# The FFN's first weights: split while tokens are made, kept in device memory, loaded as attention ends; the last batch without projections for a next one

## The chip, the cores and the metric

The kernel is one program on one core of a Trainium2 chip. It is written engine by engine: TensorE (PE), VectorE (DVE), ScalarE (ACT), GpSimd (POOL) and SyncE (SP) each run a list of their own and meet at semaphores. The metric is the device time of one execution in microseconds (us), lower is better.

## What is computed

One transformer block with early fusion, for 8 batches:

```python
h = _L0_tok_ref(x, freq_bands, W)                  # sin and cos of 6 bands, then 512 x 6912 by 6912 x 192
h = jnp.concatenate([h, txt], axis=1)              # 544 rows of 192
h = h + _L0_attn_ref(_layernorm(h), w_qkv, w_o)    # 12 heads of 64
h = h + _L0_ffn_ref(_layernorm(h), phi, w1, b1, w2, b2)

# inside _L0_ffn_ref (soft mixture of experts: E = 4 experts, S = 256 slots each, H = 768)
logits = einsum('bnd,esd->bnes', x, phi)
dispatch = softmax(logits, axis=1); combine = softmax(logits over E*S)
slots = einsum('bnd,bnes->besd', x, dispatch)
h = gelu(einsum('besd,edh->besh', slots, w1) + b1)
y = einsum('besh,ehd->besd', h, w2) + b2
out = einsum('besd,bnes->bnd', y, combine)
```

All data is float32. Where products run on TensorE in its faster float32r form, an operand is split first: a high half (the value rounded to float32r) and a low half (the value less the high half); the products of the halves are summed.

## The kernel before

The program has three phases, one after another, each in a block of its own; at the end of a block all five engines wait for each other. The rows h (8 batches of 5 tiles of 128 or 32 rows by 192) stay in SBUF throughout.

**Token phase** (`tok_phase`, 0 to about 576 us). The input channels come in 5 chunks of 128 partitions, and each chunk has 3 pairs of frequency bands, so a batch has 15 units. For a unit VectorE makes the turns (`tok_shifted` L210, `tok_whole` L213, `tok_turn` L221, `tok_absturn` L226), ScalarE their sines (L259, L262; L266 in the last chunk) and TensorE multiplies them by the token weights (L322). Turns and sines have 3 buffers each, so VectorE may be some units ahead of ScalarE, and ScalarE of TensorE. ScalarE copies a finished batch to h (L275). GpSimd makes a few constants at the start, and near the end the low halves of attention's weights (`at_w0l` L183, `at_w1l` L186).

**Attention** (`attn_phase`, to about 1736 us). The order on TensorE, ScalarE and VectorE is written out by hand in ATTN_ORDER, one list per engine for one batch. In it `Qp.m` is the projection of q (m = 0) or k (m = 1) for a pair p of heads (L865), `Sn.i` the scores of head n, query tile i, `Tn.i` the transposes of the probabilities, `Pn.t` their product with v, `Yn` the output projection, and `V` the projection of v. `R0` and `R1` transpose the normalised rows of the NEXT batch (L829), and `Q0.0`, `Q0.1` project its first pair of heads. They stand among the last two heads' steps. Scores and projections take turns in two PSUM slots, transposes in two PSUM banks. SyncE copies each pair's projections into stacked operands (`stack`, 14 DMAs, L612 to L621), in the order of pairs 1 to 5 and then 0 for the next batch. In the last batch too, R0, R1, Q0.0 and Q0.1 and the copies of pair 0 were done; nobody read what they gave.

**FFN** (`ffn_phase`, to the end). TensorE transposes the normalised rows (`TR`, L1341), and ScalarE and VectorE write the halves (L1151, L1228). Meanwhile SyncE loads phi, w1, the biases and w2. ScalarE makes the high halves of phi and w1 (L1157 to L1161), VectorE the low ones (L1235 to L1241), and GpSimd then clears the last tile of `ff_logit` and `ff_comb` (L1136, L1137), in which phi and w1 had been staged. Only then does the loop over 8 batches run as in its later rounds; `ff_order` gives its order (L is logits, H the first expert product, O the output).

Of the kernel before, what the change touches and what calls it, by code (L numbers as in the profile page):

```python
# [24 lines left out]
P = 128  # L25
# [57 lines left out]
class Lead:  # L83


    def __init__(self, nc, ctx, sem, h, rows):
        def sb(name, shape, dt=F32):
            return ctx.enter_context(nc.sbuf_tensor(name, shape, dt))
        self.rows = rows
        self.x0h, self.x0l, self.x1s = (sb(n, [P, N], F32R) for n in ("at_x0h", "at_x0l", "at_x1s"))  # L90
# [15 lines left out]
def tok_phase(nc, sem, h, lead, aps):  # L106

    x_d, w_d, f_d, txt_d, w0_d, w1_d = aps
# [7 lines left out]
    with ExitStack() as ctx:  # L116
# [11 lines left out]
        stage = sb("at_stage", [P, W3])  # L128
        acc = [ctx.enter_context(nc.psum_tensor(f"tok_acc{t}", [P, 512], F32)) for t in range(4)]
# [43 lines left out]
        def _(pool):  # L173
# [6 lines left out]
                               pattern=[[-1, P]], channel_multiplier=1).then_inc(rows.ident_ok, 1)  # L180

# [269 lines left out]
def attn_order(engine):  # L451


    names = {"Q": "QK", "P": "PV", "R": "TR"}
    steps = []
    for token in ATTN_ORDER[engine].split():
        name = token.rstrip("0123456789.")
        steps.append((names.get(name, name), *(int(i) for i in token[len(name):].split("."))))
    return steps


def attn_phase(nc, sem, h, lead, wo_d):

    steps, act_steps, dve_steps = (attn_order(engine) for engine in ("tensor", "scalar", "vector"))
    slot_of = {s: i for i, s in enumerate(x for x in steps if x[0] in ("TR", "QK", "S", "Y"))}
    bank_of = {s: i for i, s in enumerate(x for x in steps if x[0] in ("T", "Y"))}
    slot_users = list(slot_of)
    PRO = [("TR", 0), ("TR", 1), ("QK", 0, 0), ("QK", 0, 1)]
    qk_index = {s: i for i, s in enumerate(x for x in steps if x[0] == "QK")}
    NSLOT, NBANK = len(slot_of), len(bank_of)  # L470
    with ExitStack() as ctx:
# [7 lines left out]
        w0h, w0l, w1h, w1l = lead.w0h, lead.w0l, lead.w1h, lead.w1l  # L479
        wo = sb("at_wo", [P, NH, D])  # L480
# [25 lines left out]
        slot_full = Tally(sem("at_slot_full"), NSLOT)  # L506
        bank_full = Tally(sem("at_bank_full"), NBANK)
# [35 lines left out]
        def full_wait(eng, it, step):  # L543
            if ahead(it):
                eng.wait_ge(pro_full, PRO.index(step) + 1)
            else:
                slot_full.wait(eng, it, slot_of[step] + 1)
# [13 lines left out]
        def slot_view(k, tq, width):  # L561
            return slots[k % 2][0:tq, :, 0:width]
# [9 lines left out]
        def wait_slot_free(eng, b, k):  # L572

            for back in range(1, NSLOT + 1):
                if (k - back) % NSLOT % 2 == k % 2:
                    break
# [915 lines left out]
```

## Time and profile before

| | |
|---|---|
| median of 3 runs | 2471.61 us (2471.46 to 2472.91) |
| the profiled execution's own time | 2472.48 us |
| its span, first to last instruction | 2470.7 us |
| mean granted TensorE clock | 0.991 of full speed |
| busy: TensorE, VectorE, ScalarE, GpSimd | 95%, 71%, 59%, 10% of the span |

A span has idle stretches on the busiest engine too; the page's line of waits gives an engine's idle time just before a group of instructions, with the instruction that ended it. "PEclk" is the clock that TensorE was granted, 1.00 for 2.4 GHz and 0.50 for 1.2 GHz. Durations of TensorE instructions overlap, so its rate is read from starts.

### The profile page before, as it was taken

Reading aid. Unit: us, or ns where it says so; the run is one execution under the profiler, and the core shown is the slowest. Engines: PE = TensorE matmul, PEld = TensorE weight load, DVE = VectorE, ACT = ScalarE, POOL = GpSimd, SP = SyncE. Lnnn points to the kernel's source line nnn. Section 1 sums busy time; section 2 is a strip of 40 time slices with the busy share of each in tenths; the row PEclk is TensorE's granted clock in tenths of the full one; section 3 lists DMA queues with packets and bytes.
Section 4 is the critical chain, followed back from the end, with each engine's and each line's share of the span. In section 5 each row is a group of like instructions: output and inputs, shape, how many; then the busy total and the mean of one; then the engine's idle time right before and its main releaser. Section 6 shows DMA issues by size and latency. Waiting matters only on the chain. (4 is left out here: it accounts for less than half of the span.)

```text
span 2470.7 us, 44102 instructions
## 1 busy us (share of the span) xinstructions
PE 2337.3 (95%) x15832; PEld 2193.6 (89%) x15832; DVE 1748.1 (71%) x3195; ACT 1445.6 (59%) x2966; POOL 248.0 (10%) x370
## 2 busy tenths in 40 slices
PE   8999999997999999999999999999599999999999
PEld 8999999997998989899898889989497798789788
DVE  8998888894777878777877877787536535644643
ACT  4444443453777877777777778777535435434542
POOL 0000000011120111111111111111101001000100
PEclk9999999998999999999999999999799999999999
DMA  3000000002223223232222222222300000000000
GB/s 147 22 17 21 17 17 21 17 20 66 65 53 70 50 68 70 47 71 52 66 57 68 63 52 66 57 61 65 119 3 5 7 7 0 7 7 0 7 7 7
DMA packets 67951, 101.42 MB, mean 41 GB/s; under 512 B 24944, under 2 KB 29552, under 8 KB 66544
## 3 DMA queue, kind: packets, MB, share of 16 engines
q1 hardware_dynamic: 67824, 99.73, 15.8%
q8 instruction: 79, 1.29, 0.2%
q14 instruction: 48, 0.39, 0.1%
HBM read 26.49 MB, written 3.34 MB: 12 GB/s over the span
## 5 line engine op out<-in xcount | busy, mean ns | idle before, releaser
L322 PE MATMUL tok_acc<-tok_w,tok_feat 128*128 128x192 f32 x3456 | 564.7, 327 | 10.2 <-ACT tok_feat L259 10.2
L322 PEld LDWEIGHTS tok_acc<-tok_w,tok_feat 128*128 128x128 f32 x3456 | 563.0, 190 | 11.5 <-issue 10.4
L700 ACT ACTIVATE at_pt_h<-at_bank 128x512 fp32r<-128x512 f32 (+2 forms) x576 | 303.4, 542 | 103.9 <-PE at_bank L904 65.1
L778 DVE TENSOR_REDUCE at_negmax<-at_slot 128x1 f32<-128x544 f32 (+1 forms) x432 | 308.5, 717 | 64.8 <-PE at_slot L883 49.9
L785 DVE TENSOR_TENSOR at_pt_l<-at_bank,at_pt_h 128x512 fp32r<-128x512 f32 (+1 forms) x432 | 281.1, 655 | 78.9 <-ACT at_pt_h L700 75.2
L904 PE MATMUL at_bank<-ident,at_prob 128*128 128x128 f32 (+1 forms) x1920 | 289.0, 274 | 25.8 <-DVE at_pt_h L785 16.1
L693 ACT ACTIVATE at_prob<-at_slot,at_negmax 128x544 f32<-128x544 f32 x384 | 272.2, 709 | 44.6 <-DVE at_negmax L778 41.3
L916 PE MATMUL at_o<-at_pt_h,at_v_s 128*128 128x272 f32 x960 | 264.6, 309 | 0.0
L904 PEld LDWEIGHTS at_bank<-ident,at_prob 128*128 128x128 f32 (+1 forms) x1920 | 210.3, 131 | 54.9 <-issue 44.6
L657 POOL TENSOR_TENSOR h<-at_scaled,h 128x192 f32<-128x192 f32 (+1 forms) x288 | 162.6, 593 | 944.7 <-issue 944.7
L882 PE MATMUL at_slot<-at_k_s,at_q_s 128*128 128x272 f32 x768 | 227.8, 316 | 26.6 <-ACT at_prob L693 16.9
L259 ACT ACTIVATE tok_feat<-tok_turn 128x1024 f32<-128x1024 f32 x96 | 101.6, 1058 | 228.1 <-PE tok_acc L322 203.3
L883 PE MATMUL at_slot<-at_k_z,at_q_s 128*128 128x272 f32 x768 | 206.9, 288 | 0.0
L919 PE MATMUL at_o<-at_pt_l,at_v_s 128*128 128x272 f32 x768 | 204.4, 288 | 0.0
L221 DVE SCALAR_TENSOR_TENSOR tok_turn<-tok_x,tok_freq,tok_whole 128x512 f32<-128x512 f32 x240 | 174.6, 769 | 41.9 <-ACT tok_feat L262 20.8
L882 PEld LDWEIGHTS at_slot<-at_k_s,at_q_s 128*128 128x128 f32 x768 | 144.9, 189 | 37.8 <-ACT at_prob L693 25.0
L916 PEld LDWEIGHTS at_o<-at_pt_h,at_v_s 128*128 128x128 f32 x960 | 174.4, 188 | 4.0 <-DVE at_pt_h L785 1.3
L936 PE MATMUL at_slot<-at_wo,at_o_s 128*128 128x192 f32 x768 | 142.6, 329 | 6.4 <-ACT at_o_s L704 6.4
L883 PEld LDWEIGHTS at_slot<-at_k_z,at_q_s 128*128 128x128 f32 x768 | 145.3, 189 | 0.0
L919 PEld LDWEIGHTS at_o<-at_pt_l,at_v_s 128*128 128x128 f32 x768 | 145.1, 189 | 0.0
L1304 DVE TENSOR_TENSOR ff_y<-ff_slot,ff_b 128x192 f32<-128x192 f32 x64 | 19.9, 353 | 172.4 <-PE ff_slot L1414 172.4
L1207 ACT ACTIVATE ff_hid<-ff_slot,ff_b 128x256 f32<-128x256 f32 x192 | 73.5, 481 | 111.0 <-PE ff_slot L1333 111.0
(187 smaller groups left out, 4660.5 us busy)
## 6 DMA issues: line engine op xcount, KB each, us to landing
at_k_s<-at_qk_h SPq DMA_DIRECT2D x196, 136.0 KB, 2.4
at_q_s<-at_qk_h SPq DMA_DIRECT2D x98, 136.0 KB, 2.4
at_q_s<-at_q_l SPq DMA_DIRECT2D x98, 136.0 KB, 2.4
at_k_z<-at_k_l SPq DMA_DIRECT2D x98, 136.0 KB, 2.4
tok_x<-in_x_dram SPq DMA_DIRECT2D x40, 256.0 KB, 2.6
tok_w<-in_w_tok_dram SPq DMA_DIRECT2D x4, 1152.0 KB, 9.4
out_dram<-h SPq DMA_DIRECT2D x8, 384.0 KB, 2.7
at_stage<-in_w_qkv_dram SPq DMA_DIRECT2D x2, 1152.0 KB, 11.2
```

Source lines behind the costliest of these rows:

```text
L221: dve.scalar_tensor_tensor(turn[:, s, jj, :], x[:, c, :], freq[:, j:j + 1], whole[:, jj, :], ALU.mult, ALU.subtract).then_inc(turn_ok.sem, 1)
L322: last = pe.matmul(acc[t][:, 0:D], feat[:, s, kind, jj, t * P:(t + 1) * P], w[:, k, :], start=(k == 0), stop=(k == NKU - 1))
L657: pool.tensor_tensor(row, scaled[0:TQ[t], n % 2, t - 2, :], row, ALU.add).then_inc(pool_added.sem, 1)
L693: act.activation(dst.rearrange("p (a n) -> p a n", a=2), slot_view(slot_of[step], tq, HALF), ACT.Exp, bias=negmax[0:tq, n, i:i + 1], accum ...
L700: last = act.activation(dst, src, ACT.Copy)
L778: dve.tensor_reduce(negmax[0:tq, n, i:i + 1], slot_view(slot_of[step], tq, HALF), AXXY, ALU.max, negate=True).then_inc(max_ok.sem, 1)
L785: last = dve.tensor_tensor(dst, src, high.bitcast(F32), ALU.subtract)
L882: pe.matmul(slot[0:tq, a, 0:HALF], q_s[:, par, e, q], k_s[:, par, e, k], start=True, stop=False)
L883: last = pe.matmul(slot[0:tq, a, 0:HALF], q_s[:, par, e, q], k_z[:, par, e, k], start=False, stop=True)
L904: last = pe.transpose(bank[0:kw, t * P:(t + 1) * P], prob[:, n % 2, t, (i - 1) * P:(i - 1) * P + kw], ident[:, :])
L916: last = pe.matmul(o_ps[:, a, 0:HALF], v_s[:, t, n, :], pt_h[:, t, q], start=(t == 0), stop=(t == NTILE - 1))
L919: last = pe.matmul(o_ps[:, a, 0:HALF], v_s[:, t, n, :], pt_l[:, t, q], start=False, stop=False)
```

## The change

1. **Splitting early.** Right after its constants in the token phase GpSimd takes phi and w1 in 8 pieces of 128 x 1024. Each piece is loaded into `kept_part`, rounded into `kept_part_h`, subtracted into `kept_part_l`, and both parts are written to six tensors in device memory (`kept_...`). The next piece is loaded when both writes have landed.
2. **Loading at attention's end.** Behind the last stacking that is still done, SyncE loads the six tensors into the SBUF that attention's rows and weights had held, and into room of their own for phi's first halves. The FFN's own loads of phi and w1, its splits, and GpSimd's wait for them are gone. TensorE waits for `ff_phi_in` ahead of the logits and for `ff_w1_in` ahead of the first expert product. `ff_b2` is loaded in two parts.
3. **The last batch** leaves out R0, R1, Q0.0, Q0.1 and the stacking of pair 0. For this the lists are laid out as one program of (step, batch), and slots and banks are numbered over all batches. The second projection ahead of batch 0 no longer waits for `at_proj_l` of the first.

Core of the diff:

```diff
@@ Lead, tok_phase
+        self.kept = {n: nc.dram_tensor(n, (P, w), F32R, kind="Internal").ap() for n, w in
+                     (("kept_phi0h", ES), ("kept_phi0l", ES), ("kept_phi1s", ES),
+                      ("kept_w0h", NE * FH), ("kept_w0l", NE * FH), ("kept_w1s", NE * FH))}
...
+            pieces = [(phi0_d, "phi0", 0), (phi1_d, "phi1", 0)]
+            pieces += [(src, name, c) for src, name in ((w1a_d, "w0"), (w1b_d, "w1")) for c in range(0, NE * FH, ES)]
+            for i, (src, name, c) in enumerate(pieces):
+                cols = slice(c, c + ES)
+                if i:
+                    pool.wait_ge(lead.kept_ok, 32 * i)
+                pool.dma_start(part[:, :], src[:, cols]).then_inc(part_in, 16)
+                pool.wait_ge(part_in, 16 * (i + 1))
+                pool.tensor_copy(part_h[:, :], part[:, :]).then_inc(part_done, 1)
+                pool.wait_ge(part_done, 2 * i + 1)
+                pool.tensor_tensor(part_l[:, :], part[:, :], part_h[:, :].bitcast(F32),
+                                   ALU.subtract).then_inc(part_done, 1)
...
+                for dst, piece in dsts:
+                    pool.dma_start(dst, piece).then_inc(lead.kept_ok, 16)
@@ attn_program
+    return [(step, b + off) for b in range(-1, NB) for step, off in steps
+            if 0 <= b + off < NB and not (b + off == NB - 1 and (step[0] == "TR" or step[:2] == ("QK", 0)))]
@@ attn_phase, SyncE
-                    stack(b, p)
-
-            sp.wait_ge(stacked[0].sem, (NB + 1) * stacked[0].per)
+                    if (b, p) != (NB - 1, 0):
+                        stack(b, p)
+
+            sp.wait_ge(lead.kept_ok, 32 * 8)
+            for dst, name, done in ((lead.phi0h, "phi0h", lead.phi_in), (lead.phi0l, "phi0l", lead.phi_in),
+                                    (lead.phi1s, "phi1s", lead.phi_in), (lead.e0h, "w0h", lead.w1_in),
+                                    (lead.e0l, "w0l", lead.w1_in), (lead.e1s, "w1s", lead.w1_in)):
...
+                sp.dma_start(dst.bitcast(F32), lead.kept["kept_" + name].bitcast(F32)).then_inc(done, 16)
@@ attn_phase, TensorE
-                        elif PRO.index(step) == 3:
-                            proj_l.wait(pe, b, qk_index[step])
@@ ffn_phase
-            sp.dma_start(stage_phi0, phi0_d).then_inc(phi_in, 16)
-            sp.dma_start(stage_phi1, phi1_d).then_inc(phi_in, 16)
-            sp.dma_start(stage_w0, w1a_d).then_inc(w1_in, 16)
-            sp.dma_start(stage_w1, w1b_d).then_inc(w1_in, 16)
...
-            pool.wait_ge(w1_in, 32)
-            pool.wait_ge(w_lo, 4)
-            pool.memset(logit[:, NTILE - 1, :], 0.0).then_inc(w_lo, 1)
-            pool.memset(comb[:, NTILE - 1, :], 0.0).then_inc(w_lo, 1)
+            pool.memset(logit[:, NTILE - 1, :], 0.0).then_inc(const_ok, 1)
+            pool.memset(comb[:, NTILE - 1, :], 0.0).then_inc(const_ok, 1)
...
-            act.wait_ge(w_lo, 6)
-            act.wait_ge(b_in, 32)
+            act.wait_ge(const_ok, 4)
+            act.wait_ge(b_in, 48)
...
-            pe.wait_ge(w_lo, 2)
+            pe.wait_ge(lead.phi_in, 48)
```

On GpSimd, at the start of the token phase, the constants were followed by attention's low halves (L183, L186):

```order
L177 MEMSET hn 128x256
L179 ISA [waits ident_ok]
L179 AFFINE_SELECT ident<-ident 128x128
L183 TENSOR_TENSOR at_w0l<-at_stage,at_w0h 128x2304 [waits at_w_hi]
L186 TENSOR_TENSOR at_w1l<-at_stage,at_w1h 128x2304 [waits at_w_hi]
```

Now the first of 8 pieces stands there, and the next begins behind its two writes:

```order
L193 AFFINE_SELECT ident<-ident 128x128
L202 DMA kept_part<-in_phi_dram 128x1024
L204 CAST kept_part_h<-kept_part 128x1024 [waits kept_part_in]
L206 TENSOR_TENSOR kept_part_l<-kept_part,kept_part_h 128x1024 [waits kept_part_done]
L216 DMA kept_phi0h<-kept_part_h 128x1024 [waits kept_part_done]
L216 DMA kept_phi0l<-kept_part_l 128x1024
L202 DMA kept_part<-in_phi_dram 128x1024 [waits kept_ok]
```

Five instructions a piece, three of them DMAs that GpSimd issues, are ahead of the low halves of attention's weights.

On VectorE, at the start of the FFN, the splits stood between the rows' halves and the loop:

```order
L1228 TENSOR_TENSOR ff_rows_or_low<-ff_slot,ff_rows_or_low 128x544 [waits ff_tr_h,ff_const]
L1228 TENSOR_TENSOR ff_rows_or_low<-ff_slot,ff_rows_or_low 128x544 [waits ff_tr_h]
L1235 TENSOR_TENSOR ff_phi0l<-ff_logit,ff_phi0h 128x1024 [waits ff_w_hi]
L1236 TENSOR_TENSOR ff_phi1s<-ff_logit,ff_phi1s 64x1024
L1239 TENSOR_TENSOR ff_w0l<-ff_logit,ff_w0h 128x3072 [waits ff_w_hi]
L1241 TENSOR_TENSOR ff_w1s<-ff_comb,ff_w1s 64x3072
L1245 UNCONDITIONAL_BRANCH [waits ff_b_in]
L1245 ISA
L1254 TENSOR_REDUCE ff_nmh<-ff_slot 128x1 [waits ff_full]
```

Now the loop follows the rows' halves:

```order
L1259 TENSOR_TENSOR ff_rows_or_low<-ff_slot,ff_rows_or_low 128x544 [waits ff_tr_h,ff_const]
L1259 TENSOR_TENSOR ff_rows_or_low<-ff_slot,ff_rows_or_low 128x544 [waits ff_tr_h]
L1266 UNCONDITIONAL_BRANCH [waits ff_b_in]
L1266 ISA
L1275 TENSOR_REDUCE ff_nmh<-ff_slot 128x1 [waits ff_full]
```

The four splits and the wait for their high halves are gone; the wait for the biases has stayed.

On TensorE, among the steps of the last two heads in the last batch, step T10.1 was followed by the ten matmuls of Q0.0. Of these the last five stand here, then T10.2 (`at_bank<-ident`) and the first of the scores S11.1 (`at_k_s`, `at_k_z`):

```order
L865 MATMUL at_slot<-at_x0h,at_w0h 128x272
L865 MATMUL at_slot<-at_x0l,at_w0h 128x272
L865 MATMUL at_slot<-at_x0h,at_w0l 128x272
L865 MATMUL at_slot<-at_x1s,at_w1h 128x272
L865 MATMUL at_slot<-at_x1s,at_w1l 128x272
L904 MATMUL at_bank<-ident,at_prob 128x128 [waits at_ptr_l,at_exp_ok]
L904 MATMUL at_bank<-ident,at_prob 128x128 x3
L882 MATMUL at_slot<-at_k_s,at_q_s 128x272 [waits at_exp_ok]
L883 MATMUL at_slot<-at_k_z,at_q_s 128x272
```

Now T10.1, T10.2 and S11.1 follow each other:

```order
L952 MATMUL at_bank<-ident,at_prob 128x128 [waits at_scaled_ok,at_exp_ok]
L952 MATMUL at_bank<-ident,at_prob 128x128 x3
L952 MATMUL at_bank<-ident,at_prob 128x128 [waits at_ptr_l,at_exp_ok]
L952 MATMUL at_bank<-ident,at_prob 128x128 x3
L930 MATMUL at_slot<-at_k_s,at_q_s 128x272 [waits at_added,at_scaled_ok]
L931 MATMUL at_slot<-at_k_z,at_q_s 128x272
```

The ten matmuls of Q0.0 have gone from between T10.1 and T10.2; T10.2 waits for the same semaphores as before.

## Rows read from the trace of the kernel before

**Rows 1.** Stretches at the FFN start: busy by engine, PEclk, DMA share, GB/s.

```profile
1738.41:1746.11 7.70, 0.00 (x0) 0.01 (x1) 3.61 (x4) 2.62 (x3) 0.00 (x0) 0.50 1.03 433
1746.11:1750.54 4.43, 4.43 (x10) 3.48 (x11) 0.00 (x0) 1.84 (x1) 0.00 (x0) 0.50 1.06 434
...
1753.18:1765.39 12.21, 0.01 (x2) 0.04 (x2) 8.01 (x5) 3.28 (x5) 1.84 (x2) 0.69 0.06 27
1765.39:1771.50 6.11, 6.01 (x18) 3.90 (x19) 4.64 (x10) 4.46 (x10) 0.00 (x0) 0.51 0.00 0
...
1746.11:1850.83 104.72, 88.89 (x529) 77.00 (x529) 49.66 (x98) 46.43 (x87) 8.48 (x7) 0.91 0.08 34
1850.83:1938.78 87.95, 83.75 (x530) 73.86 (x529) 43.46 (x97) 39.84 (x84) 6.63 (x5) 1.00 0.02 5
```

**Rows 2.** VectorE and GpSimd at the FFN start: start, duration, line, tiles.

```profile
1739.10 0.72 DVE L1228 TENSOR_TENSOR ff_rows_or_low<-ff_slot,ff_rows_or_low 128x544 fp32r<-128x544 f32 x1 [0.26 <-ACT ff_rows_or_low L1151]
...
1757.55 3.36 DVE L1241 TENSOR_TENSOR ff_w1s<-ff_comb,ff_w1s 64x3072 fp32r<-64x3072 f32 x1
...
1761.92 0.95 POOL L1137 MEMSET ff_comb<- 128x1024 f32 x1
```

**Rows 3.** Last stacking issue of pair 5 on SyncE; a 512 KB load's landing.

```profile
1693.21 1.24 SPq L621 DMA_DIRECT2D at_k_z<-at_k_l  x2
...
ff_logit<-in_phi_dram SPq DMA_DIRECT2D x2, 512.0 KB, 4.0
```

**Rows 4.** Timeline of TensorE and VectorE in attention's last 25 us.

```profile
1711.64 0.71 PE L829 MATMUL at_slot<-ident,hn 128*128 128x128 f32 x5
...
1713.92 0.36 PE L865 MATMUL at_slot<-at_x0h,at_w0h 128*128 128x272 f32 x1
...
1715.36 0.63 PE L904 MATMUL at_bank<-ident,at_prob 128*128 128x128 f32 x4
...
1725.35 0.60 PE L904 MATMUL at_bank<-ident,at_prob 128*128 128x128 f32 x4
...
1715.00 0.21 DVE L785 TENSOR_TENSOR at_pt_h<-at_bank,at_pt_h 32x64 fp32r<-32x64 f32 x1
...
1724.23 0.69 DVE L785 TENSOR_TENSOR at_pt_l<-at_bank,at_pt_h 128x512 fp32r<-128x512 f32 x1 [1.56 <-ACT at_pt_h L700]
```

**Rows 5.** Token phase, batches 0 to 2: VectorE's turns, ScalarE's sine and copy out.

```profile
71.36 1.41 DVE L221 SCALAR_TENSOR_TENSOR tok_turn<-tok_x,tok_freq,tok_whole 128x512 f32<-128x512 f32 x2
...
136.50 1.42 DVE L221 SCALAR_TENSOR_TENSOR tok_turn<-tok_x,tok_freq,tok_whole 128x512 f32<-128x512 f32 x2
...
81.79 0.97 ACT L275 ACTIVATE h<-tok_acc 128x192 f32 x4
...
147.63 1.06 ACT L259 ACTIVATE tok_feat<-tok_turn 128x1024 f32<-128x1024 f32 x1 [1.46 <-DVE tok_turn L221]
...
152.13 0.97 ACT L275 ACTIVATE h<-tok_acc 128x192 f32 x4
```

**Rows 6.** GpSimd's low half of attention's weights, and VectorE meanwhile.

```profile
506.93 5.42 POOL L183 TENSOR_TENSOR at_w0l<-at_stage,at_w0h 128x2304 fp32r<-128x2304 f32 x1 [505.13 <-ACT at_w0h L285]
...
506.59 6.32 DVE L221 SCALAR_TENSOR_TENSOR tok_turn<-tok_x,tok_freq,tok_whole 128x512 f32<-128x512 f32 x2
...
535.67 5.79 DVE L210 TENSOR_SCALAR tok_shifted<-tok_x,tok_freq 128x512 f32<-128x512 f32 x2
```

**Rows 7.** One-input GpSimd instructions in the FFN, and VectorE beside them.

```profile
2049.51 3.26 POOL L1060 TENSOR_SCALAR ff_disp<-ff_disp,ff_rd 128x544 f32<-128x544 f32 x2 [9.07 <-DVE ff_rd L1054]
...
2051.15 0.99 DVE L1060 TENSOR_SCALAR ff_disp<-ff_disp,ff_rd 128x544 f32<-128x544 f32 x1
```

**Rows 8.** Attention's start: TensorE, SyncE's issues, and the clock.

```profile
580.24 0.59 PE L865 MATMUL at_slot<-at_x0h,at_w0h 128*128 128x272 f32 x1 [1.47 <-DVE at_q_l L771]
...
585.27 2.52 SPq L617 DMA_DIRECT2D at_k_s<-at_qk_h  x4
...
580.00:582.00 2.00, 1.76 (x8) 1.76 (x9) 0.19 (x1) 0.00 (x0) 1.71 (x3) 0.53 0.77 273
```

More of the change, by code:

```diff
@@ L479, in attn_phase @@
         w0h, w0l, w1h, w1l = lead.w0h, lead.w0l, lead.w1h, lead.w1l
+        lead.phi0h, lead.phi0l = (sb(n, [P, ES], F32R) for n in ("ff_phi0h", "ff_phi0l"))
         wo = sb("at_wo", [P, NH, D])
@@ L546, in full_wait, with bank_wait, slot_at @@
             else:
-                slot_full.wait(eng, it, slot_of[step] + 1)
+                eng.wait_ge(slot_full, slot_of[step, it] - 1)
+        def bank_wait(eng, it, step):
+            eng.wait_ge(bank_full, bank_of[step, it] + 1)
+        def slot_at(it, step):
+            return slots[slot_of[step, it] % 2]
         def transposed(low, k, i):
@@ L570, in v_rows, with wait_slot_free @@
             return [slice(0, P)] if t < NTILE - 1 else [slice(0, NT), slice(NT, 2 * NT)]
[L572 to L576, printed above, removed]
-            unit = slot_users[(k - back) % NSLOT]
+        def wait_slot_free(eng, b, step):
+            unit, it = slot_users[slot_of[step, b] - 2]
             kind = unit[0]
+            if kind == "Y":
+                scaled_ok.wait(eng, it, 2 * unit[1] + 1)
             tally, count = {
@@ L664, in _, with run @@
             proj_h.start(act, 2)
-            def run(order, b):
-                for step in order:
+            def run(order):
+                for step, b in order:
                     kind = step[0]
@@ L697, in run @@
                         n, i = step[1:]
-                        bank_full.wait(act, b, bank_of[step] + 1)
-                        for dst, src in transposed(False, bank_of[step], i):
+                        bank_wait(act, b, step)
+                        for dst, src in transposed(False, bank_of[step, b], i):
                             last = act.activation(dst, src, ACT.Copy)
@@ L723, in run @@
                                 last.then_inc(scaled_ok.sem, 1)
-            run(PRO[2:], -1)
+            run([(step, -1) for step in PRO[2:]])
             act.wait_ge(zero_ok, 9)
-            for b in range(NB):
-                run(act_steps, b)
+            run(act_steps)
         @block.vector
@@ L735, in _, with run @@
             proj_l.start(dve, 2)
-            def run(order, b):
-                for step in order:
+            def run(order):
+                for step, b in order:
                     kind = step[0]
@@ L770, in run @@
                         low = (k_l if m else q_l)[:, :].rearrange("p (a n) -> p a n", a=2)
-                        dve.scalar_tensor_tensor(low, slot_view(slot_of[step], P, HALF), (1.0 if m else 0.125),
+                        dve.scalar_tensor_tensor(low, slot_view(b, step, P, HALF), (1.0 if m else 0.125),
                                                  qk_h[:, m, :].rearrange("p (a n) -> p a n", a=2).bitcast(F32),
@@ L938, in run @@
                                 last.then_inc(done, 1)
-                        last.then_inc(bank_full.sem, 1)
+                        last.then_inc(bank_full, 1)
             pe.wait_ge(lead.w_lo, 2)
-            run(PRO[2:], -1)
+            run([(step, -1) for step in PRO[2:]])
             pe.wait_ge(zero_ok, 9)
             pe.wait_ge(wo_in, 16)
-            for b in range(NB):
-                run(steps, b)
+            run(steps)
 def ffn_order():
```

169 lines of the change are left out of this document (85 added, 84 removed).

## Prediction

> **What bounds the kernel now.** I read the page first: TensorE is busy for 95% of the span, so time is won only where it idles or works at half clock, and lost wherever a feeder falls behind it. The page's slices show one poor slice, where the FFN starts. The windows there [rows 1] are the main view. TensorE does nothing from 1738.41 to 1746.11 and from 1753.18 to 1765.39, and between and behind these idle times it runs at a granted clock of 0.50 for 4.43 us and of 0.51 for 6.11 us. The first FFN batch, from its first logits to the next batch's, takes 104.72 us and the second 87.95. The timeline [rows 2] shows what it waited for: the normalised rows were split by 1739.82, but VectorE's split of w1 ended at 1760.91 and GpSimd's clearing of the stage at 1762.87.
>
> The second place to read is the token phase, since there the change puts new work on GpSimd. TensorE is fed there by VectorE, through ScalarE [rows 5]. VectorE needs 136.50 - 71.36 = 65.1 us for the 15 units of a batch. TensorE needs 152.13 - 81.79 = 70.3 us, read from the copies that end its batches. So VectorE gains 5.2 us a batch, starting from almost nothing.
>
> **The change, part by part.**
>
> *FFN start.* The logits may begin once the rows' low half is done, at 1739.82 [rows 2], in place of 1746.11 [rows 1]: 6.3 us less a handover of 0.1 gives 6.2. The first batch then lacks the stall inside: 104.72 - 87.95 = 16.8 us [rows 1]. TensorE still arrives there after a pause and with its clock at 0.50, so one stretch of half clock stays. By the two stretches seen it lasts 4.43 to 6.11 us, and costs half of that; I take 2.6. Together -20.4 us, between -20.0 and -20.8. Biases now are first in SyncE's queue, ahead of w2, and 512 KB took 4.0 us to land [rows 3]; VectorE needs them only after the first logits, so I cost this wait at nothing. Its cover is those 4 us, from the barrier to the end of the row halves, and the logits behind them.
>
> *Are the loads in time?* SyncE issued pair 5's last stacking at 1693.21 for 1.24 us [rows 3]; the six loads come right behind. They are 3 x 512 KB and 3 x 1536 KB, 6.3 MB. At the 433 GB/s of such loads [rows 1] that is 14.5 us, so they land near 1712, over 20 us ahead of need. Nothing is queued behind them on SyncE but the FFN's start, since pair 0 isn't stacked any more. I cost them at nothing; if they came only after the barrier, they would cost about 14 us.
>
> *Attention's end.* TensorE loses 10 transposes and 20 matmuls. Five transposes are recorded with 0.7 us, and ten matmuls take 1715.36 - 1713.92 = 1.4 us [rows 4], together 4.2 us. But T10.2 needed VectorE's low half, which ended at 1715.21; it began at 1715.36. T11.3 needed the one that ended at 1724.92 and began at 1725.35. So the projections mostly filled a wait that stays. What is saved is R1's 0.7 or a little less, the two remainders of 0.15 and 0.4, and something from a lighter ScalarE and VectorE: I take 1.5 us, within 0 and 4.2.
>
> *Attention's start.* The second projection no longer waits 1.47 us [rows 8]. Scores wait for SyncE's stacking, and its queue issued the copies of k only at 585.27, behind those of q, when k had been projected. So nothing is gained.
>
> *The splits on GpSimd.* The trace has this contention, elsewhere. While GpSimd subtracted 2304 columns from two SBUF inputs for 5.42 us [rows 6], two turns of VectorE took 6.32 us; undisturbed, 1.41 [rows 5]. VectorE lost 4.9 us. The second such time two shorter instructions took 5.79 us. So a piece's subtraction, of 1024 columns, costs VectorE 4.9 x 1024 / 2304 = 2.2 us. For the rounding there is no row. Below stands nothing. Above stands the whole duration of a one-input instruction: 3.26 / 2 us for 544 columns [rows 7], so 3.1 us for 1024. The same rows show that VectorE's instruction beside it was late by only 0.99 - 0.50 = 0.5 us; scaled to 1024 columns that is 0.95. I take this, as it is the only effect seen: 3.15 us a piece, 25 us for eight, bounds 2.2 and 5.3.
>
> How much reaches TensorE depends on VectorE's lead. The first turn of batch 1 is done at 72.77 and a sine takes 1.06 [rows 5], so its features could be ready at 73.9, where TensorE comes for them at about 81.5: a lead of 7.6 us. For batch 2 it is 136.50 + 1.42 + 1.06 + 0.1 = 139.1 against 151.8: 12.7 us. A piece takes about 15 us: three issues of 0.6 as on SyncE, a load of 4.0 [rows 3], 3.2 for the two instructions, two writes of together 1 MB for 4.0 + 1.2 (the second 512 KB at 433 GB/s, [rows 1]), and small waits. I put the first rounding at 7 us. By batch 1's first features (73.9 + 5 x 3.15 = 89.7, when the sixth piece has begun) six pieces have struck: 18.9 - 7.6 = 11.3 us late. By batch 2's first, all eight: 25.2 - 12.7 = 12.5 us late. Later the lead only grows, so TensorE is **12.5 us** late for good. It will also wait in small portions; the clock stood at 0.53 after short waits at attention's start [rows 8]. For that I add 1 us, between 0 and 6.
>
> *Sum.* -20.4 - 1.5 + 12.5 + 1 = -8.4 us. The profiled execution took 2472.48 us, 1.8 more than its span, and 0.9 more than the median of the runs; set against the median, 2471.61 - 8.4 = **2463.2 us**.
>
> **The rivals.** Without any loss in the token phase the time would be 2471.6 - 21.9 = 2449.7 us. Each rival is this plus its loss.
>
> *The splits are hidden.* If GpSimd's DMAs are slow, the pieces spread out. With 25 us a piece only six or seven strike before batch 2, and the loss is 5 to 9 us. With 40 us a piece a batch sees 1.75 of them, 5.5 us, which VectorE's gain of 5.2 us a batch takes up. With the rounding free, it is 8 x 2.2 - 12.7 = 4.9 us. Time 2450 to 2458. For it: no row shows a DMA issued by GpSimd, and VectorE is busy nearly all the time. Against it: loads of that size landed in 4 us. The Trainium skill ("SBUF — State Buffer", section "SBUF: two separate sides") has a rule for this: GpSimd can't write the descriptors of its own DMAs while VectorE is in a two-port mode. No row here can show it.
>
> *The gain is eaten up.* Pieces that come faster (12 us each: all eight before batch 1's features, 25.2 - 7.6 = 17.6 us), or a rounding that holds VectorE for 1.5 to 2.5 us, or some stretches of half clock at 2.2 to 3.1 us each. Loss 17 to 26.8, time 2467 to 2476.5, no measurable change. For it: all these are one step from rows; against: each must go the bad way.
>
> *Slower.* One mechanism: the rounding locks VectorE for its whole recorded time, 3.1 us. Then a piece costs 5.3 us, TensorE is late by 42.4 - 12.7 = 29.7 us, and the time is about 2480. It turns the sign at 4.2 us a piece, and is measurable from 4.8. For it: the two-input instruction held VectorE for nine tenths of its duration [rows 6]. Against it: the late instruction of [rows 7]. The Trainium skill ("SBUF — State Buffer", section "Who interferes with whom") speaks for this rival: VectorE and GpSimd share a port pair that one of them holds for a whole instruction, when VectorE has two SBUF inputs or a two-port mode and GpSimd reads. The trace agrees for the two-input instruction and has less than that beside the one-input one.
>
> **How the numbers follow.** My forecast (a token loss of 8 to 17 us, time 2458 to 2466.7) gets 0.46, hidden splits 0.22, the gain eaten up 0.20, slower 0.12. 0.2% is 4.9 us, about what a measurement can tell here. The first two are faster by more than that: 0.68; the third is the same: 0.20; the fourth slower: 0.12. The range 2450 to 2476 leaves out the slower case and little else. The forecast's own range is 2458 to 2467.
>
> **What would show it.** First logits 3.4 us behind the FFN's transposes, no idle time of 12 us in the first batch, and a batch of about 90.5 us in place of 104.72. The six loads landed by about 1725, 13 us later than above, as all of attention is. Attention's end 1.5 us closer to its start. In the token phase, turns or shifts of VectorE with extra time of about 2.2 and 0.95 us, eight times each, within the first 125 us; TensorE waiting for sines late in batch 0 and at the start of batch 1, 12 to 14 us in all; the first copy out near 93 in place of 81.79. I am wrong if VectorE isn't late beside the rounding or is late by its full duration, or if pieces come much slower than every 15 us.

## The result, and the profile after

The changed kernel took 2466.23 us in the median of 20 runs (2463.72 to 2467.93), the kernel before 2472.30 us in the 20 runs beside them (2470.55 to 2474.53). The ratio is 0.9975, with a 95% interval of 0.9968 to 0.9982: faster by 6.1 us, or 0.25%. The forecast was 2463.2 us, 8.4 us faster.

The span of the profiled execution fell from 2470.7 to 2463.8 us. Events that both traces have divide these 6.9 us:

| event | before | after | shift | share of this stretch |
|---|---|---|---|---|
| TensorE starts attention | 577.28 | 593.25 | +15.97 | +16.0, token phase |
| GpSimd's fifth last addition to h | 1700.08 | 1717.02 | +16.94 | +1.0, most of attention |
| GpSimd's last addition to h | 1734.26 | 1749.66 | +15.40 | -1.5, attention's last 33 us |
| TensorE starts the FFN's transposes | 1736.61 | 1752.02 | +15.41 | 0 |
| first batch goes out | 1851.74 | 1845.96 | -5.78 | -21.2, FFN start and first batch |
| last batch goes out | 2467.41 | 2460.53 | -6.88 | -1.1, seven further batches |

So the FFN gave somewhat more than forecast (21.2 against 20.4 us), attention's end what was forecast, and the token phase took more (16.0 against 13.5 us). The +1.0 us of "most of attention" can't be told from scatter: the same stretch, from TensorE's start to the fifth last addition, took 1121.95 to 1125.21 us in the traces of the eleven experiments and 1122.80 before, and two traces of one kernel (e2 and e11) differ in it by 1.8 us. The last two shares are steadier: attention's last stretch took 32.64 to 32.67 us in each of the eleven traces with the short last batch, and 34.17 and 34.18 in the two without it; the seven further FFN batches took 615.2 to 615.5 us in each trace with the new FFN, and 616.3 to 616.4 in the three with the old one.

**FFN start.** The windows of the changed kernel from its transposes on answer to [rows 1]. They give the stretch, its length, each engine's busy time with instructions, and then the clock, DMA share and GB/s.

```profile
1752.02:1754.93 2.91, 1.35 (x10) 1.04 (x10) 1.36 (x2) 1.24 (x2) 1.62 (x2) 0.69 0.70 185
1754.93:1759.80 4.87, 4.87 (x12) 3.85 (x13) 1.22 (x3) 2.49 (x4) 0.00 (x0) 0.50 0.92 352
1759.80:1765.00 5.20, 4.66 (x21) 3.12 (x20) 4.16 (x9) 4.05 (x9) 0.00 (x0) 0.99 0.24 103
```

The logits begin 2.91 us behind the transposes where it was 9.50, and the pause of 12.21 us inside the first batch is gone. One stretch at clock 0.50 is left, 4.87 us. The last of the six loads was issued at 1714.01:

```profile
1714.01 0.45 SPq L677 DMA_DIRECT2D ff_w1s<-kept_w1s  x1
```

The page's line for it (KB, then us from issue to landing) says that it took 16.2 us. So it was there at 1730.2, 18.8 us behind the first of the six issues (1711.42; 14.5 us was forecast) and 25 us ahead of the first logits:

```profile
ff_w1s<-kept_w1s SPq DMA_DIRECT2D x1, 1536.0 KB, 16.2
```

**Attention's end.** The timeline of TensorE answers to [rows 4]. The number in brackets is TensorE's idle time and the instruction that ended it:

```profile
1720.27 0.63 PE L952 MATMUL at_bank<-ident,at_prob 128*128 128x128 f32 x4 [1.06 <-DVE at_pt_h L836]
...
1731.23 0.63 PE L952 MATMUL at_bank<-ident,at_prob 128*128 128x128 f32 x4 [0.91 <-DVE at_pt_h L836]
...
1740.72 0.63 PE L952 MATMUL at_bank<-ident,at_prob 128*128 128x128 f32 x4 [0.81 <-DVE at_pt_l L836]
```

The ten transposes and twenty matmuls that are gone took 4.2 us. In place of most of that stand waits of 1.06, 0.91 and 0.81 us for the same low and high halves, and 1.5 us is what remains, as the prediction put it. At attention's start the scores still wait for the copies of k. They begin 13.69 us behind the first projection (593.25), where it was 13.70:

```profile
606.94 0.56 PE L930 MATMUL at_slot<-at_k_s,at_q_s 128*128 128x272 f32 x1 [10.93 <-DMA at_k_z<-at_k_l]
```

**Token phase.** ScalarE's timeline at the end of batch 0 is the view with the surprise. It answers to the rows of ScalarE in [rows 5]; L295 and L298 are the two sines of a unit, L302 the one sine of a unit of the last chunk, L311 the copy of a finished batch:

```profile
87.59 1.15 ACT L298 ACTIVATE tok_feat<-tok_absturn,tok_sc 128x1024 f32<-128x1024 f32 x1 [0.21 <-DVE tok_absturn L262]
93.22 1.06 ACT L295 ACTIVATE tok_feat<-tok_turn 128x1024 f32<-128x1024 f32 x1 [4.49 <-DVE tok_turn L257]
94.48 1.15 ACT L298 ACTIVATE tok_feat<-tok_absturn,tok_sc 128x1024 f32<-128x1024 f32 x1 [0.20 <-DVE tok_absturn L262]
95.54 0.97 ACT L311 ACTIVATE h<-tok_acc 128x192 f32 x4
...
104.00 1.06 ACT L295 ACTIVATE tok_feat<-tok_turn 128x1024 f32<-128x1024 f32 x1 [4.05 <-PE tok_acc L358]
...
168.41 0.97 ACT L311 ACTIVATE h<-tok_acc 128x192 f32 x4
```

TensorE, in the same stretch:

```profile
84.43 4.31 PE L358 MATMUL tok_acc<-tok_w,tok_feat 128*128 128x192 f32 x16 [3.55 <-ACT tok_feat L302]
95.90 16.27 PE L358 MATMUL tok_acc<-tok_w,tok_feat 128*128 128x192 f32 x83 [7.16 <-ACT h L311]
```

TensorE finished batch 0 at 84.43 + 4.31 = 88.74 us. It could not begin batch 1 before 95.90, although the features of unit 0 were there at 88.74. It waited for ScalarE's copy (h L311), which empties the accumulators. ScalarE's program has the first two units of the next batch ahead of that copy, and unit 1's sines waited for VectorE until 93.22. So of the 13.8 us by which the copy is late (95.54 against 81.79), its place in ScalarE's list makes 6.8 us. The clock was low after both waits, as the windows show (PEclk is the third number from the end). The 0.76 of the first line is a mean: the clock was 0.52 from 85.0 to 87.5, behind the wait of 3.55 us, and 1.00 from 87.5 to 90.0:

```profile
85.00:90.00 5.00, 3.74 (x16) 3.44 (x14) 4.81 (x7) 2.21 (x2) 1.81 (x2) 0.76 0.34 105
90.00:95.00 5.00, 0.00 (x0) 0.00 (x0) 4.97 (x5) 1.57 (x2) 3.08 (x3) 0.58 0.31 66
95.00:100.00 5.00, 4.10 (x13) 4.10 (x14) 4.77 (x8) 3.72 (x7) 0.57 (x1) 0.50 0.49 147
100.00:105.00 5.00, 5.00 (x29) 5.00 (x28) 4.84 (x4) 1.00 (x1) 4.16 (x2) 0.90 0.13 49
```

Unit 0 of batch 1 therefore took TensorE from 95.90 to 104.00, where the sine released by it begins: 8.1 us, where the next unit took 5.2. From there on TensorE is not late any further: the second copy comes at 168.41, 16.3 us after that of before, and attention starts 16.0 us late.

What a piece costs is seen on VectorE, here beside the sixth piece:

```profile
88.38 1.41 DVE L249 TENSOR_SCALAR tok_whole<-tok_shifted 128x1024 f32<-128x1024 f32 x1
89.91 3.29 DVE L257 SCALAR_TENSOR_TENSOR tok_turn<-tok_x,tok_freq,tok_whole 128x512 f32<-128x512 f32 x2
```

and on GpSimd (L204 the rounding, L206 the subtraction):

```profile
88.10 1.14 POOL L204 CAST kept_part_h<-kept_part 128x1024 fp32r<-128x1024 f32 x1 [3.24 <-DMA kept_part<-in_w1b_dram]
89.32 2.66 POOL L206 TENSOR_TENSOR kept_part_l<-kept_part,kept_part_h 128x1024 fp32r<-128x1024 f32 x1
```

Beside the rounding, `tok_whole` takes 1.41 us in place of 0.69. Beside the subtraction, two turns take 3.29 in place of 1.41. Together that is 2.6 us. Over all eight pieces, the first turns of batch 2 give the sum. Before, they began at 136.50 [rows 5], and now:

```profile
158.29 1.42 DVE L257 SCALAR_TENSOR_TENSOR tok_turn<-tok_x,tok_freq,tok_whole 128x512 f32<-128x512 f32 x2
```

158.29 - 136.50 = 21.8 us, or 2.7 us a piece, where the prediction had 3.15.

### The profile page after: what moved, and what is told of

The parts are those of the page before. It is cut to its first block and busy times, and to the rows that moved or that the text cites. A ratio compares the mean times of both kernels' runs of the same rounds, so it can differ in the third digit from the quotient of the medians.

```text
span 2463.8 us, 44044 instructions
## 1 busy us (share of the span) xinstructions
PE 2333.4 (95%) x15802; PEld 2191.1 (89%) x15802; DVE 1758.8 (71%) x3187; ACT 1438.6 (58%) x2958; POOL 296.2 (12%) x410
## 5 line engine op out<-in xcount | busy, mean ns | idle before, releaser
L358 PE MATMUL tok_acc<-tok_w,tok_feat 128*128 128x192 f32 x3456 | 570.5, 329 | 20.7 <-ACT tok_feat L295 10.0
L295 ACT ACTIVATE tok_feat<-tok_turn 128x1024 f32<-128x1024 f32 x96 | 101.6, 1058 | 239.1 <-PE tok_acc L358 183.7
L257 DVE SCALAR_TENSOR_TENSOR tok_turn<-tok_x,tok_freq,tok_whole 128x512 f32<-128x512 f32 x240 | 181.0, 795 | 36.4 <-ACT tok_feat L298 16.6
L984 PEld LDWEIGHTS at_slot<-at_wo,at_o_s 128*128 128x128 f32 x768 | 122.7, 190 | 10.5 <-issue 8.0
```

The lines of the kernel that those rows point to most:

```text
L358: last = pe.matmul(acc[t][:, 0:D], feat[:, s, kind, jj, t * P:(t + 1) * P], w[:, k, :], start=(k == 0), stop=(k == NKU - 1))
L984: last = pe.matmul(dst, o_s[:, rows], wo[:, n, :], start=True, stop=True)
```

## The experiments

All edits are to the changed kernel unless the text says otherwise. "The spaced run" is e2. Times are medians, and each ratio is to the kernel before on the same chip.

| run | median us | ratio to before, 95% | copies out, first to fourth | attention starts |
|---|---|---|---|---|
| changed kernel | 2466.23 | 0.9975 (0.9968 to 0.9982) | 95.5, 168.4, 238.8, 309.1 | 593.3 |
| e1, copy of batch 0 earlier | 2465.90 | 0.9974 (0.9964 to 0.9985) | 88.6, 166.2, 238.0, 308.3 | 592.5 |
| e2, pieces spaced | 2449.62 | 0.9906 (0.9891 to 0.9922) | 82.4, 152.7, 223.1, 293.4 | 577.6 |
| e3, no arithmetic | 2449.07 | 0.9903 (0.9888 to 0.9918) | as e2 | 577.6 |
| e4, last batch alone | 2472.71 | 0.9998 (0.9989 to 1.0007) | as before | 576.9 |
| e5, pieces alone | 2489.22 | 1.0070 (1.0057 to 1.0084) | 95.7, 168.9, 239.2, 309.6 | 594.1 |
| e6, rounding only | 2451.74 | 0.9918 (0.9905 to 0.9932) | 83.5, 153.9, 224.2, 294.5 | 578.7 |
| e7, all copies earlier | 2457.87 | 0.9944 (0.9930 to 0.9958) | 88.9, 162.4, 232.4, 302.6 | 586.5 |
| e8, pieces from batch 1 | 2458.66 | 0.9947 (0.9933 to 0.9961) | 83.0, 158.2, 231.7, 302.1 | 586.2 |
| e9, pieces from batch 2 | 2454.78 | 0.9933 (0.9919 to 0.9946) | 81.4, 151.8, 224.3, 297.5 | 581.6 |
| e10, spaced, copies earlier | 2450.09 | 0.9906 (0.9891 to 0.9921) | 82.3, 152.5, 222.7, 292.9 | 576.8 |
| e11, e2 once more | 2448.92 | 0.9905 (0.9890 to 0.9920) | 82.5, 152.8, 223.2, 293.5 | 577.7 |

**e1: the copy out of batch 0 ahead of unit 1's sines.**

```diff
             units(0, range(2))
-            with act.Fori(0, NB - 1) as b:
+            units(0, range(2, NU))
+            units(1, range(1))
+            copy_out(0)
+            units(1, range(1, 2))
+            with act.Fori(1, NB - 1) as b:
```

> The changed kernel, with ScalarE's order different once: the copy out of batch 0 stands behind the sines of unit 0 of batch 1 and ahead of those of unit 1. Theory A (the copy out behind late sines): in the changed kernel TensorE ended batch 0 at 88.7 us and stood until 95.9, because ScalarE did not copy before unit 1's sines, which waited for VectorE until 93.2. Here the copy comes at about 88.8, TensorE begins batch 1 at about 89.1, and no later unit's sines come too late for it (unit 6, the latest, has them at 121.6 and would be wanted at 123.2): 6.8 us less, range 5 to 8, so about 2459.5 us, with attention starting at about 586.5. Theory B (as the prediction had it: TensorE's delay is what VectorE lost less its lead, whatever the order): TensorE only waits later in the batch, and the time stays within 1 us of the changed kernel's 2466.

The time did not move (2465.90 us), so theory A missed by 6.4 us. But the trace does not show theory B either, in which the order plays no part. ScalarE's timeline, first at the end of batch 0 and then at the end of batch 1:

```profile
88.56 0.97 ACT L311 ACTIVATE h<-tok_acc 128x192 f32<-128x192 f32 x4
...
165.14 1.15 ACT L298 ACTIVATE tok_feat<-tok_absturn,tok_sc 128x1024 f32<-128x1024 f32 x1 [0.20 <-DVE tok_absturn L262]
166.19 0.97 ACT L311 ACTIVATE h<-tok_acc 128x192 f32 x4
```

TensorE's:

```profile
166.56 13.73 PE L362 MATMUL tok_acc<-tok_w,tok_feat 128*128 128x192 f32 x74 [5.85 <-ACT h L311]
```

The wait at the end of batch 0 went as theory A had it: the copy came at 88.56, 7.0 us earlier. TensorE then used up VectorE's lead, and at the end of batch 1 the next copy stood behind unit 1's sines again. That made a new wait of 5.85 us, with a lower clock behind it (0.66 on average from 165 to 170 us): from this copy to the next it took 237.98 - 166.19 = 71.8 us in place of 70.35. What counts at each batch's end is whether VectorE is ahead enough for the last sines in front of the copy. The rule can be put in numbers; the lead is what VectorE had lost, less what of it reached the copy. At the first copy VectorE had lost 16.1 us (its second pair of turns of batch 1 ended at 93.20; before, at 72.77 + 4.32 = 77.09, by [rows 5] and the spacing of 4.32 us) and the copy, at 95.54, was 13.8 us late (81.79 before), so the lead was 2.4 us. At the second copy of this run VectorE had lost 21.6 us, as its first turns of batch 2 began at 158.11. The copy was 166.19 - 152.13 = 14.1 us late, so the lead was 7.5. It then grows by VectorE's 5.2 us a batch.

**e2: the pieces spaced, two to a batch, from batch 2 on** (counted from 0).

```diff
                 if i:
                     pool.wait_ge(lead.kept_ok, 32 * i)
+                pool.wait_ge(acc_out.sem, 4 * (i // 2 + 3))
                 pool.dma_start(part[:, :], src[:, cols]).then_inc(part_in, 16)
```

> The changed kernel, with GpSimd's pieces held back: pieces 0 and 1 wait for the copy out of batch 1, 2 and 3 for that of batch 2, and so on to batch 4. Nothing else changes; all pieces still run. Theory A (VectorE gains 5.2 us a batch on TensorE, and by the end of batch 1 is ahead by its three buffers): two pieces cost it 5.5 us in a batch of 70.3, which its lead of about 12 us and that gain take up; no TensorE wait and no half clock is left in the token phase, attention starts at 577.3 as in the kernel before, and the time is 2466 - 16.3 = about 2450 us (2448.5 to 2452). Theory B (the pieces cost TensorE directly, by their DMAs beside the loads of x, or by SBUF traffic, so that it does not matter where they stand): within 3 us of 2466.

2449.62 us, as theory A said, and 2448.92 when it was run again (e11). The pieces cost VectorE as much as ever. Here are VectorE's shifts beside the third piece:

```profile
228.84 3.76 DVE L247 TENSOR_SCALAR tok_shifted<-tok_x,tok_freq 128x512 f32<-128x512 f32 x2
```

and GpSimd:

```profile
228.49 1.33 POOL L205 CAST kept_part_h<-kept_part 128x1024 fp32r<-128x1024 f32 x1 [3.31 <-DMA kept_part<-in_w1a_dram]
229.91 2.42 POOL L207 TENSOR_TENSOR kept_part_l<-kept_part,kept_part_h 128x1024 fp32r<-128x1024 f32 x1
```

Two shifts take 3.76 us in place of 0.88. But this is what TensorE's matmuls of the token phase waited for (idle us, times). The view sums the idle times ahead of the matmuls and those ahead of their weight loads, which are records of their own, so one wait can stand in it twice:

```profile
L359 PE MATMUL tok_acc<-tok_w,tok_feat x3456: 326/326/681, 10.0 to 576.1; 128*128 128x192 f32 x192
its engine sat idle before it (us, times) until:
  issue: 10.2, 2
  ACT tok_feat L296: 10.0, 1
  ACT h L312: 1.0, 6
```

In the changed kernel it was this:

```profile
L358 PE MATMUL tok_acc<-tok_w,tok_feat x3456: 326/326/689, 10.0 to 591.8; 128*128 128x192 f32 x192
its engine sat idle before it (us, times) until:
  ACT h L311: 15.5, 7
  issue: 10.2, 2
  ACT tok_feat L295: 10.0, 1
  ACT tok_feat L302: 7.7, 3
```

The 15.5 us hold the wait at the end of batch 0 twice (7.16 us ahead of a matmul, 7.46 ahead of its weight load), and the 7.7 us hold the one before it twice (3.55 and 3.85). All of that is gone; what is left is the first 10 us of start-up and 1.0 us for copies. The same eight pieces with the same cost to VectorE are free where VectorE is ahead.

**e3: the pieces without their arithmetic.**

```diff
-                pool.tensor_copy(part_h[:, :], part[:, :]).then_inc(part_done, 1)
...
-                pool.tensor_tensor(part_l[:, :], part[:, :], part_h[:, :].bitcast(F32),
-                                   ALU.subtract).then_inc(part_done, 1)
```

> The changed kernel without the rounding and the subtraction of the eight pieces: each piece is loaded and written twice to device memory at once, so the products with phi and w1 are other numbers; what is left is GpSimd's 24 DMAs alone. Theory A (only the two arithmetic instructions reach VectorE): VectorE's instructions in the first 125 us have their usual durations, the token phase is as in the kernel before, time about 2450 us (2448.5 to 2452). Theory B (the DMAs cost part of the 16.3 us, by delaying the first loads of x and of the token weights, or VectorE itself): 2452 to 2466.

2449.07 us, theory A. The 24 DMAs of GpSimd cost nothing in the same crowded start; the whole loss comes from the two instructions.

**e4: the short last batch alone, on the kernel before.** Its edit is the part of the change on `attn_program`, slots and `stack`, without the kept tensors.

> The kernel before with one part of the change alone: the last batch of attention leaves out R0, R1, Q0.0, Q0.1 and the stacking of pair 0. No splits in the token phase, the FFN start as before. By the trace of the changed kernel attention's last stretch became 0.6 us shorter and its start 0 to 0.3: theory A expects 0.6 to 1 us less than the kernel before, about 2471.5 us. The prediction's 1.5 us is the rival; 4.2 us, TensorE's whole work of these steps, would say that the changed kernel's gain was hidden by something else at attention's end. It also tells whether FFN batches of 87.80 us in place of 87.94 come from this part (then they are 87.80 here) or from that of the FFN.

2472.71 us against 2473.17: -0.5 us, with an interval of -2.7 to +1.7, so the medians can't tell it from nothing or from the 0.6 to 1.5 us in question, but exclude 4.2 us. TensorE's waits in its trace are those of the changed kernel:

```profile
1704.29 0.63 PE L908 MATMUL at_bank<-ident,at_prob 128*128 128x128 f32 x4 [1.06 <-DVE at_pt_h L792]
...
1715.27 0.63 PE L908 MATMUL at_bank<-ident,at_prob 128*128 128x128 f32 x4 [0.91 <-DVE at_pt_h L792]
...
1724.75 0.63 PE L908 MATMUL at_bank<-ident,at_prob 128*128 128x128 f32 x4 [0.81 <-DVE at_pt_l L792]
```

Between GpSimd's additions at 1701.05 and 1733.69 lie 32.64 us, as in the changed kernel, and 34.18 before: 1.5 us less. Attention from its start to the first of these took 1.3 us more, which is within what this stretch differs by from trace to trace (see the result). So the 1.5 us rest on the traces. The FFN batches of this run keep their length (616.35 us from the first batch out to the last one's second half, 616.28 before, 615.17 in the changed kernel). The 1.1 us over seven batches thus come from the FFN's part of the change.

**e5: the pieces alone, on the kernel before.** Its edit is the added code on GpSimd with its buffers.

> The kernel before with one part of the change alone: GpSimd's eight pieces in the token phase, whose results nobody reads; attention and the FFN are those of before. Theory A (the parts of the change add up): the first copy out comes near 95.5 us and attention starts 16 us later, as in the changed kernel, and the FFN keeps its stall: 2473 + 16.3 = 2489 us (2487 to 2491). Theory B (part of the 16.3 us was made up later, or belongs to the new order of attention): 2480 to 2486.

2489.22 us against 2472.24, 17.0 us slower: theory A. The first copy comes as late as in the changed kernel:

```profile
95.74 0.97 ACT L304 ACTIVATE h<-tok_acc 128x192 f32 x4
```

**e6: the rounding without the subtraction.** The edit takes out the subtraction as in e3, keeps the rounding, and writes `part_h` to both places.

> The changed kernel without the eight subtractions: each piece is loaded, rounded, and the rounded half is written in place of the low half too, so the products are other numbers. It sizes the rounding alone, the term with no row in the kernel before. In the changed kernel VectorE's instruction beside a rounding took 1.41 to 1.52 us in place of 0.69, and the third copy of the loss is the two-input one. Theory A (a rounding costs VectorE about 0.8 us): 6 roundings lie ahead of the first copy out, 4.8 us less the 2.4 us that VectorE was ahead there, so the copy out comes 2.4 us late, nothing is added later (6.4 us in all against 7.7 us at the second), time 2449.6 + 2.4 = 2452 us (2451 to 2454). Theory B (the rounding locks VectorE for its whole 1.4 us on average): 6 x 1.4 - 2.4 = 6 us late, 2455.6 us.

2451.74 us, theory A. VectorE's turns beside the sixth rounding and, last, its first turns of batch 2:

```profile
74.64 2.19 DVE L254 SCALAR_TENSOR_TENSOR tok_turn<-tok_x,tok_freq,tok_whole 128x512 f32<-128x512 f32 x2
...
142.15 1.41 DVE L254 SCALAR_TENSOR_TENSOR tok_turn<-tok_x,tok_freq,tok_whole 128x512 f32<-128x512 f32 x2
```

GpSimd:

```profile
74.80 1.50 POOL L204 CAST kept_part_h<-kept_part 128x1024 fp32r<-128x1024 f32 x1 [3.39 <-DMA kept_part<-in_w1b_dram]
```

A rounding of 1.50 us made two turns 0.78 us longer. But the 1.50 us are not the time for which GpSimd held VectorE up. The longest rounding shows it, with VectorE beside it:

```profile
85.53 2.10 POOL L204 CAST kept_part_h<-kept_part 128x1024 fp32r<-128x1024 f32 x1 [3.42 <-DMA kept_part<-in_w1b_dram]
85.50 1.22 DVE L259 SCALAR_TENSOR_TENSOR tok_absturn<-tok_turn 128x1024 f32<-128x1024 f32 x1
86.64 1.66 DVE L243 TENSOR_SCALAR tok_shifted<-tok_x,tok_freq 128x512 f32<-128x512 f32 x2
```

VectorE's instruction that was running kept its usual 1.22 us, to 86.72. The rounding ended 0.9 us behind that, and the two shifts, begun meanwhile, took 1.66 us in place of 0.88. All eight roundings look like this: each ends 0.9 to 1.0 us behind the instruction that VectorE was in, and the one that VectorE starts beside it is 0.56 to 0.83 us longer. So the recorded time of a rounding holds GpSimd's own wait for VectorE, and theory B, which took it whole (1.4 us on average), came out too high for that reason. The turns of batch 2 began at 142.15, 5.65 us later than the 136.50 before: 0.7 us a rounding. That leaves (21.8 - 5.65) / 8 = 2.0 us for a subtraction.

**e7: every copy out ahead of unit 1's sines.**

```diff
-                units(b + 1, range(2))
+                units(b + 1, range(1))
                 copy_out(b)
+                units(b + 1, range(1, 2))
```

> The changed kernel, with the copy out of every batch between the sines of units 0 and 1 of the next batch, and not for batch 0 alone. The run with batch 0 alone moved the wait: the first copy out came at 88.6 us in place of 95.5, but TensorE then had no lead left and stood 5.9 us at the end of batch 1, since that copy stood behind unit 1's sines (to 166.1), and attention started only 0.8 us earlier. Theory A (what counts is VectorE's lead for the last sines that stand ahead of a copy out, at each boundary until the pieces' loss is made good): here the second copy out follows unit 0's sines, which end at 162.0, so it comes 4.2 us earlier, attention starts at about 588.3, time 2465.9 - 4.2 = 2461.7 us (2460 to 2463). Theory B (VectorE's total loss passes to TensorE whatever the order): 2465 to 2467.

2457.87 us: theory A's direction, but 8.0 us below e1 where 4.2 was expected, and outside its range. The second copy came where it was expected, behind unit 0's sines:

```profile
161.37 1.15 ACT L298 ACTIVATE tok_feat<-tok_absturn,tok_sc 128x1024 f32<-128x1024 f32 x1 [0.20 <-DVE tok_absturn L262]
162.43 0.97 ACT L311 ACTIVATE h<-tok_acc 128x192 f32 x4
```

It is 3.8 us earlier than in e1. The copies that follow are 5.6 and 5.7 us earlier than in e1, and attention's start is 6.0 us earlier. Most of the rest of the expectation's miss is the clock: from the second copy to the third it took 70.0 us in place of e1's 71.8. Later batches took 70.2 us in place of 70.35. That accounts for 6.0 us. The two profiled executions, 2460.02 and 2465.53 us, lie 5.5 us apart; the further 2 us between the medians stand in no trace.

**e8 and e9: the pieces one behind the other, from a later point.** One line ahead of the loop over pieces, 8 for e8 and 12 for e9:

```diff
+            pool.wait_ge(acc_out.sem, 8)
             for i, (src, name, c) in enumerate(pieces):
```

> The changed kernel, with the first piece waiting for the copy out of batch 0 (at 82 us); the eight then run one behind the other as in the changed kernel, to about 190 us. Each costs VectorE 21.8 / 8 = 2.7 us. Theory A (the lead that counts is that of unit 1's sines at a copy out: 2.4 us at the first, 7.7 at the second, 5.2 more at each later one): 21.8 - 12.9 = 8.9 us late at the third copy out, with 0 to 2 us for the clock, time 2449.6 + 9 to 11 = 2459.5 us (2457.5 to 2461.5). Theory B (the prediction's lead, that of unit 0's first sine: 12.7 us at batch 2, 17.9 at batch 3): 21.8 - 17.9 = 3.9 us late, 2453.5 us. Theory C (only the crowded start-up matters): no loss, 2450 us.

> As the run before it, but the first piece waits for the copy out of batch 1 (at 152 us), so that only the distance of the pieces differs from the run that spaced them two to a batch. Theory A: VectorE is then 7.7 us ahead less 1 us for which its buffers held it, and gains 5.2 us a batch; all eight pieces strike within 108 us, 21.8 - (7.7 - 1 + 2 x 5.2) = 4.7 us late by the fourth copy out, time 2454.3 us (2452 to 2456.5). If it is 2450 again, VectorE's lead in mid-batch counts for more than that and the pieces need no spacing.

Both came as the lead has it, within their expected ranges. In e8 the third copy is 8.7 us later than in the spaced run, where 8.9 was worked out, and no later one adds anything; 2458.66 us. In e9 the fourth copy is 4.1 us late against 4.7; 2454.78 us. Theory B of e8, the lead that the prediction used, gave 3.9 us and is excluded, and so is theory C, by which only the start-up mattered.

**e10 and e11: both edits together, beside the spaced run.**

> The changed kernel with both edits: pieces spaced two to a batch from the copy out of batch 1 on, and each copy out between the sines of units 0 and 1. With the copies there, the late batches of the token phase took 70.19 us from copy to copy, in place of 70.35 in all other kernels. If that holds where TensorE never waits, seven batches give 1.1 us: 2448.5 us against 2449.6 (run beside it). If that was only TensorE making good an earlier delay, no difference.

> The kernel with spaced pieces once more, unchanged, on the same chip as the one with both edits, to compare the two: 2449.6 us (2448 to 2451.5).

2450.09 against 2448.92 us, with intervals that overlap: no gain that these runs can show, though the copies are again 70.2 us apart. The spaced kernel is the one to keep, 0.9% faster than before.

## Why the prediction came near, and where it missed

*FFN start*: right in its mechanism, and a little small. It forecast -20.4 us, at most -20.8; the trace has -21.2. Logits came 2.91 us behind the transposes in place of 3.4, and from first logits to the first batch out it took 91.0 us, where 105.6 less 14.2 is 91.4. The further 1.1 us of seven later batches were not foreseen. They come with the FFN's part of the change, as they are in every trace that has it, and no run tells what they are.

*Loads*: in time by 25 us, as forecast, though they took 18.8 us in place of 14.5. *Attention's end*: 1.5 us, right, with the waits for T10.2 and T11.3 grown as described. *Attention's start*: no gain, right.

*The price of a piece*: 0.7 + 2.0 = 2.7 us measured (e6), 0.95 + 2.2 forecast. The Trainium skill ("SBUF — State Buffer", section "Who interferes with whom") has the second engine to issue block until the first is done. The trace agrees in the main, and for both instructions. In e6 a rounding held VectorE for at most the 0.9 to 1.0 us behind VectorE's running instruction, and VectorE lost 0.7 us on average. In the changed kernel the subtraction at 75.69 lasted 3.22 us, but ended 2.2 us behind the VectorE instruction that ran until 76.68, and VectorE lost 2.0 us. So the rival "slower" fell mainly for its size: VectorE is held for most of the rounding, but the rounding itself is 0.9 us for 1024 columns and not 3.1, which was scaled from another instruction [rows 7]. The forecast's 0.95 us was scaled from that instruction as well, so that it came near is luck.

*From VectorE's loss to TensorE's*: this step failed, and its error and that of the price partly cancelled, which is luck: the lead was 5.2 us too large, and eight pieces were 3.4 us too dear. "12.5 us late for good" took the lead for unit 0's first sine, 7.6 us at batch 1 and 12.7 at batch 2. What TensorE needs is the copy out, and that stands behind the second sine of unit 1: the lead is 2.4 and 7.5 us (e1), as e8 and e9 bear out. With the measured 2.7 us a piece and the prediction's own lead the sum would be 21.8 - 12.7 = 9.1 us, where the first copy is 13.8 us late. The order alone is worth 6.8 us at attention's start (e7 against the changed kernel). The prediction named first features, not the copy, as what TensorE comes for, though the copy out was the very row from which it read the 70.3 us.

*The clock*: 1 us forecast within 0 to 6, 2.5 measured: the first copy is 13.8 us late, the second 16.3, and between them TensorE never waits again: what took longer is unit 0, with a mean clock of 0.68 from 95.90 to 104.00. The low clock behind the wait of 3.55 us cost nothing, as ScalarE's copy came later anyway. So 13.5 was forecast for the token phase and 16.0 to 16.3 came. That the whole is off by only 2.3 us is in part luck as well, since the FFN gave 0.8 + 1.1 us more than forecast.

*What would show it*: "the first copy out near 93": it came at 95.54. TensorE waited 3.55 + 7.16 us at batch 0's end, in place of 12 to 14 for sines. "I am wrong if VectorE isn't late beside the rounding or is late by its full duration": it was late by 0.7 us, less than every recorded duration, but by most of the 0.9 us for which it can have been held. Only the first two roundings were 22.3 us apart. From the second on they came every 12.5 to 15.3 us, near the 15 forecast, so the slow DMAs of the rival "splits hidden" did not exist. Its base, 2449.7 us without any loss in the token phase, is what the spaced kernel reached (2449.6 and 2448.9).

## What to carry to other kernels

A helper engine's work that holds up the feeder costs the bound engine only what exceeds the feeder's lead, so place it by the lead: the same eight pieces cost 16 us from the first microsecond, 9 from batch 1, 4 from batch 2, and nothing two to a batch. Measure that lead at the instruction that the bound engine truly waits for, which may be a small copy queued behind work for the next round, and look at every boundary, since a wait that is removed at one comes back at the next until the loss is made good. When a part of a change costs more than the other parts bring, ask first whether it can simply start later.

## What the runs showed of the hardware

Beside these roundings and subtractions GpSimd and VectorE took turns by whole instructions. The VectorE instruction that was running kept its usual time. GpSimd's record, which began meanwhile, ended 0.9 to 1.0 us behind it for a rounding of 1024 float32 columns (e6) and 2.2 us behind it for a subtraction (changed kernel). The next VectorE instruction was 0.56 to 0.83 us longer beside the one and 1.9 to 2.1 us beside the other.

GpSimd's own DMAs kept their pace beside a VectorE that was busy for 96% of the time (10 to 120 us of the changed kernel): six loads of 512 KB landed in 3.7 us in the median, where SyncE's took 4.0 [rows 3]. Only at start-up, beside the first loads of x and weights, were they slower: 7.3 us for the first two loads, 8.1 and 9.9 us for the first two writes.

TensorE's clock in the changed kernel was 0.52 behind 3.55 us without work, 1.00 again from 87.5 to 90 us, and 0.50 from 95 to 100 us, behind 7.16 us without work; in e1, where TensorE went straight on with batch 1 at the same place, the clock was at 1.00 from 90 to 100 us.
